# Around the last two attention tiles: queue order, maxima turn and output-layer lead changed in a post-norm block

**Profile.** How to read it: one execution, slowest core, us unless ns; L and a number is a source line. 1 busy time by engine, 2 the same in 40 slices (tenths; PEclk the granted TensorE clock), 3 DMA queues, 4 the chain that set the end, 5 groups by cost and what they waited for, 6 DMA issues and landing times.

```text
span 277.0 us, 4698 instructions
## 1 busy us (share of the span) xinstructions
PE 224.7 (81%) x1512; PEld 140.9 (51%) x1512; DVE 198.2 (72%) x711; ACT 156.5 (57%) x222; POOL 81.1 (29%) x169
## 2 busy tenths in 40 slices
PE   1999999899978999998998789945976976886340
PEld 1888888567745444444444344422443854454220
DVE  2466723455579799999999899973668499544973
ACT  5357844600007688887887678853591355434662
POOL 3000000301023455555555455534766000101221
PEclk9999999999995699999999999995597999877996
DMA  5765133590005677777888787474510200011122
GB/s 183 234 203 179 28 123 77 108 156 4 0 15 105 118 136 139 141 136 141 169 174 168 159 147 128 70 232 169 166 62 2 76 1 2 0 38 38 44 94 92
DMA packets 13365, 29.47 MB, mean 106 GB/s; under 512 B 2845, under 2 KB 4125, under 8 KB 11805
## 3 DMA queue, kind: packets, MB, share of 16 engines
q1 hardware_dynamic: 13340, 29.17, 45.9%
HBM read 12.32 MB, written 2.20 MB: 52 GB/s over the span
## 4 chain that ended last, share of the span: by engine, by line
PE 29%; DVE 14%; SPq 9%; issue 7%; ACT 5%; DMA 5%; DVEq 0%
PE pv L482 9%; PE ring L464 6%; PE ring L529 6%; DVE masked_scores L794 5%; DMA qkr<-negrows 5%; PE ring L444 5%; SPq L301 4%; PE ring L568 2%; SPq L293 2%; SPq L285 1%; SPq L307 1%; DVE y L969 1%; DVE stat L941 1%; DVE z L918 1%; PE ring L541 1%
## 5 line engine op out<-in xcount | busy, mean ns | idle before, releaser
L794 DVE CUSTOM_DVE_ANT_0 masked_scores<-ring,causal 128x512 bf16<-128x512 f32 (+3 forms) x256 | 107.8, 486 | 5.6 <-PE ring L444 2.9
L643 ACT ACTIVATE probs<-ring 128x1024 f32<-128x1024 f32 x80 | 80.8, 1024 | 36.8 <-PE ring L464 35.4
L1076 POOL TENSOR_SCALAR_AFFINE_SELECT probs<-probs 128x512 f32<-128x512 f32 x64 | 40.7, 649 | 48.6 <-ACT probs L643 48.6
L482 PE MATMUL pv<-probs,v_ring 128*32 128x128 f32 (+3 forms) x512 | 48.8, 482 | 3.0 <-DVE pv_sb L852 3.0
L464 PE MATMUL ring<-qkr 51*128 51x512 f32 (+3 forms) x256 | 40.7, 376 | 12.6 <-DMA qkr<-negrows 7.0
L444 PE MATMUL ring<-qkr 48*128 48x512 f32 (+3 forms) x256 | 39.1, 363 | 6.9 <-ACT negrows L657 2.3
L464 PEld LDWEIGHTS ring<-qkr 51*128 51x128 f32 x256 | 22.9, 202 | 34.1 <-DVE rowmax L794 17.3
L444 PEld LDWEIGHTS ring<-qkr 48*128 48x128 f32 x256 | 23.1, 195 | 23.4 <-issue 15.4
L401 PE MATMUL ring<-x_hi,w_hi 128*128 128x512 f32 x56 | 22.6, 404 | 5.7 <-DVE x_lo L754 5.7
L482 PEld LDWEIGHTS pv<-probs,v_ring 128*32 128x32 f32 x512 | 13.0, 114 | 20.6 <-issue 16.2
L401 PE MATMUL ring<-x_lo,w_hi 128*128 128x512 f32 x56 | 22.3, 398 | 0.0
(11 more groups left out here) (115 smaller groups left out, 329.1 us busy)
## 6 DMA issues: line engine op xcount, KB each, us to landing
qkr<-slots SPq DMA_DIRECT2D x32, 384.0 KB, 6.2
raw<-in_xT SPq DMA_DIRECT2D x8, 256.0 KB, 3.7
xb<-in_x SPq DMA_DIRECT2D x2, 1024.0 KB, 6.9
out<-res SPq DMA_DIRECT2D x8, 256.0 KB, 2.0
late<-pv_sb SPq DMA_DIRECT2D x24, 64.0 KB, 5.6
late<-recips SPq DMA_DIRECT2D x6, 256.0 KB
raw<-in_WqT SPq DMA_DIRECT2D x4, 256.0 KB, 3.4
raw<-in_WkT SPq DMA_DIRECT2D x4, 256.0 KB, 3.2
```

The source lines that it names most:

```text
L482: mm = nc.tensor.matmul(pv[32 * q:32 * q + 32, j * P:L], v_ring[r2][:, b * KC + j, 32 * hh:32 * hh + 32], probs[r2][:, off:off + w], start ...
L643: nc.scalar.activation(o, ring[:, first:second + 1, :], ACT.Exp, scale=HD ** -0.5).then_inc(exp_done, 1)
L794: op = nc.vector.tensor_tensor_reduce(to, ring[:, s_banks(k, u)[hh], col:col + width], causal[:, L - width:L], 1.0, BIG, ALU.add, ALU.max, ...
L1076: nc.gpsimd.affine_select(out=v, in_=v, compare_op=ALU.is_ge, fill=0.0, base=0, pattern=[[0, S4], [1, P]], channel_multiplier=-1).then_inc ...
```

**Starting point.**

| what | value |
|---|---|
| time, median of 3 (lowest to highest) | 279.62 us (278.35 to 280.53) |
| profiled execution: its time, its span | 278.68 us, 277.0 us |
| PE busy, share of the span | 224.7 us, 81% |
| DVE busy | 198.2 us, 72% |
| ACT busy | 156.5 us, 57% |
| POOL busy | 81.1 us, 29% |
| chain that ended last | PE 29%, DVE 14%, SPq 9%, issue 7%, ACT 5%, DMA 5% |

**Reference program.**

```python
# x: (2, 512, 512) f32, 32 heads of 16, causal
q, k, v = (x @ W.T + b, split into heads, for Wq, Wk, Wv)
att = softmax(where(causal, q @ k.T / 4, -inf))
a = (att @ v) @ Wo.T + bo
x = layernorm(x + a)
s = max(max|x| per token, 1e-8) / 127
y = (round(x / s).int8 @ weight_q.T).int32 * s * weight_scale + bias
out = layernorm(x + y)
```

**Change tried.** SyncE puts the rows of tile 14 out ahead of the sums, the input rows `xb`, the integer weights and the output bias, and those loads go behind the rows of tile 15 and the last reciprocals. TensorE turns the maxima of tile 15 ahead of the first turned scores of tile 14, and ScalarE copies them ahead of that tile's exponentials. VectorE takes the copy of tile 14's product ahead of work on tokens, and moves parts of the scaling. GpSimd adds the output bias only after its last tile's masks. The output layer runs up to five token tiles ahead of the integer layer instead of four.

```diff
@@ SyncE
                 move_out(k - 4, r, KC - 2)
-                if r == 3:
-                    move_sums(KC - 2)
-                    load_x(0)
-                    sp.wait_ge(staged[3], 32 * KC)
-                    sp.dma_start(wf_words[:, :, :], WfT.rearrange("(k p) n -> p k n", p=P)).then_inc(late_loaded, 16)
-                    sp.dma_start(bo_all[:, :], bo.partition_broadcast(P)).then_inc(late_loaded, 16)
                 set_rows(k - 1, (r + 3) % 4)
                 if r == 2:
                     send(0, 2)
-                if r == 3:
-                    spread(0, 2)
+            move_sums(KC - 2)
+            spread(0, 2)
+            set_rows(NG - 1, 3)
             send(2, 3)
-            set_rows(NG - 1, 3)
             spread(2, 3)
+            sp.wait_ge(staged[3], 32 * KC)
+            sp.dma_start(bo_all[:, :], bo.partition_broadcast(P)).then_inc(late_loaded, 16)
+            load_x(0)
+            sp.dma_start(wf_words[:, :, :], WfT.rearrange("(k p) n -> p k n", p=P)).then_inc(late_loaded, 16)
             load_x(1)
@@ TensorE
+                if n == NG - 1:
+                    pe.wait_ge(exp_done, UNITS * (NG - 2) - 2)
                 wait_all(pe, (maxsplit, n + 1), (mt_copied, n))
                 nc.tensor.transpose(mt_of(n), maxparts[r2][:, :, :, :].rearrange("p h r x -> p (h r x)"),
...
-            step(NG, 0, 0, s=False, m=1)
+            step(NG, 0, 0, s=False, m=0)
...
             for t in range(NT):
                 transposes(t)
-                if t + 4 < NT:
-                    wait_pos(pe, z_done, t)
-                    out_proj(t + 4, PARTS_OF[1][:1])
-                    if t == 0:
-                        out_proj(t + 4, PARTS_OF[1][1:])
+                if t == 0:
+                    out_proj(4, PARTS_OF[1])
+                if t + 5 < NT:
+                    pe.wait_ge(z_done, t + 1)
+                    out_proj(t + 5, PARTS_OF[1][:1])
                 int_layer(t)
-                if 0 < t and t + 4 < NT:
-                    out_proj(t + 4, PARTS_OF[1][1:])
+                if t + 5 < NT:
+                    out_proj(t + 5, PARTS_OF[1][1:])
@@ ScalarE (copy_rows: what stood in step's "if m:")
-            step(NG, 0, 0, v=False, m=1)
+            copy_rows(NG, 0)
+            step(NG, 0, 0, v=False, m=0)
             step(NG + 1, 1, 0, v=False, m=0)
@@ VectorE
             reciprocals(2, 3)
-            for m in range(2):
-                scaled(m, 0)
             dve.wait_ge(wo_loaded, 16 * KC)
             for k in range(KC):
                 dve.wait_ge(hi_done, NC + k + 1)
                 nc.vector.tensor_tensor(wo_lo[k][:, :], wo_raw[k][:, :], wo_hi[:, k, :].bitcast(F32),
                                         ALU.subtract).then_inc(wo_done, 1)
+            for m in range(2):
+                scaled(m, 0)
             copy_pv(NG - 3)
             tokens(NG - 4)
             for m in range(2):
                 attn_hi0(m)
             for m in range(2):
                 attn_lo(m, 0)
+            copy_pv(NG - 2)
             scaled(2, 0)
             tokens(NG - 3)
             attn_hi0(2)
             attn_lo(2, 0)
-            copy_pv(NG - 2)
-            for m in range(KC - 1):
-                scaled(m, 1)
+            scaled(0, 1)
             copy_pv(NG - 1)
             tokens(NG - 2)
             tokens(NG - 1)
+            for m in range(1, KC - 1):
+                scaled(m, 1)
@@ GpSimd
-            for t in range(2):
-                with_output_bias(t)
             step(NG, 0, 0, m=False)
-            for t in range(2, 4):
-                with_output_bias(t)
             step(NG + 1, 1, 0, m=False)
             NT = T // P
-            for t in range(4, NT):
+            for t in range(NT):
                 with_output_bias(t)
```

More of the change, by code:

```diff
@@ L644, in exps, with copy_rows @@
                                      scale=HD ** -0.5).then_inc(exp_done, 1)
+            def copy_rows(k, r):
+                act.wait_ge(mt_ready, k)
+                wait_pos(act, rows_set[(r + 1) % 4], 8 * (k - r) + (32 if r == 3 else 0))
+                nc.scalar.activation(negrows[(k - 1) % 2][:, :], mt_of(k - 1), ACT.Copy, scale=-1.0).then_inc(mt_copied, 1)
             def step(k, r, M, t=True, v=True, m=2):
@@ L652, in step @@
                 if m:
-                    act.wait_ge(mt_ready, k)
-                    wait_pos(act, rows_set[(r + 1) % 4], 8 * (k - r) + (32 if r == 3 else 0))
-                    nc.scalar.activation(negrows[(k - 1) % 2][:, :], mt_of(k - 1), ACT.Copy, scale=-1.0).then_inc(mt_copied, 1)
+                    copy_rows(k, r)
                 if t:
```

**Estimate beforehand.** It took idle engines on the path to set the end, at the turn to the last two tiles and in the token-tile loop: 3.8 + 2 + 2.5 + 9 - 1 = 16.3 us off, predicted 263.0 us, range 258.0 to 269.0.

**Outcome.** Change in run time: -5.3%.

| what | before | after |
|---|---|---|
| time, median (lowest to highest) | 278.99 us (277.15 to 280.53), 4 executions | 263.77 us (262.77 to 266.41), 4 executions |
| ratio, 95% interval | | 0.9472 (0.9376 to 0.9568) |
| profiled execution: its span | 277.0 us | 264.7 us, at 266.41 us the longest of the four |

Executions of one kernel differ by up to 3.4% with the clock that TensorE is granted (the kernel before took 275.73 us at a mean granted clock of 0.948 and 285.14 at 0.901), so a median of a few executions can carry some us of it.

What follows compares the result with a forecast made beforehand.

Steps and rivals of the forecast that it cites:

- The lead, 9 us forecast: Loop over token tiles: with the output layer five tiles ahead, 9 of 10.4 us of residual waits would go.
- the three waits that it read: Residuals waiting for the output layer: 2.86 us for tile 5, 3.80 for tile 6, tile 7 taken like tile 6.
- The rows of tile 14, 3.8 us for the start and 2 for the clock: Turn to the last two tiles: rows issued first start TensorE 3.8 us sooner; shorter idle lifts the clock, about 2 us.
- That the turn placed ahead helps: Start of tile 14: with tile 15's maxima turned ahead of the scores, their split, ready at 184.96, ends last.
- The copy of tile 14's product, 2.5 us: Last two tiles: copying ahead of the tokens removes most of TensorE's 3.04 us wait, 2.5 us.
- One us off for the bias additions: Before the output layer: eight GpSimd bias additions in a row fall on VectorE's work, taking 1 us off the gain.
- The way to the other side: Late loads: additions and late rows could stall until input rows are in, about 283 us; slower by over 1% 0.03.
- both stretches: The turn to the last two tiles and the loop over token tiles, each with an engine idle on the path.

**Why the prediction held, and what stood behind it.**

The forecast was 263.0 us in 258 to 269; 263.77 us were measured (ratio 0.947, interval 0.938 to 0.957). The main cause is the output layer's lead of five token tiles: with the old lead of four put back alone the kernel took 273.5 us instead of 263.8, and its residuals waited 8.85 us for the output layer again. The second is the order of DMA issues around tile 14. Distances below run from the end of the last row maxima (tile 15's) on VectorE, since the traces differ ahead of that moment.

- **The lead, 9 us forecast: right.** The argument was that a round of 8.1 us held only 4.3 us of VectorE's own work, and that two rounds for one turn of the chain free it; the three waits that it read add up to 10.46 us, not 10.4. From the residual of token tile 4 to that of tile 7 the time fell from 23.23 to 12.96 us, 10.27 off, and a round is now 4.4 us. What the argument did not name is the clock: rounds with the old lead took 6.5 us where TensorE was granted full clock and 8.1 where it was granted 0.79, and in the three rounds after it was 1.00 throughout. So about 2.1 us a round are the chain of waits, as argued, and about 1.6 came with the clock.
- **The rows of tile 14, 3.8 us for the start and 2 for the clock: right in these traces.** Tile 14's turned scores begin 1.40 us behind the last maxima instead of 5.05 (3.65 off), and 1.99 us came off between there and tile 13's tokens. With SyncE's old order put back alone, scores began after 4.61 us, the granted clock stood at 0.50, the lower level (1.2 GHz), over the next 9 us, and the distance from the last maxima to the end was 79.76 us instead of 73.37. The Trainium skill, "TensorE: Matmul & The Clock Gate", section "HAM oscillation — how this bites in real kernels", tells of a kernel in which waits on DMAs bring the lower clock back again and again; the trace agrees, 0.52 behind the 5.43 us wait before.
- **That the turn placed ahead helps: not shown.** The forecast named the split of tile 15's maxima as what ends last now, and so it was: TensorE stands idle for 1.66 us until their turn. With the old place of the turn put back, scores began 0.10 us behind the last maxima, the last tile's rows were still in time, and 260.84 us were measured (0.934 of before on its chip, by the medians). The kernel after gave 263.77 us at first and 263.44 on another chip, so that run is not shown to be faster; but the early turn was not needed.
- **The copy of tile 14's product, 2.5 us: the term that was mis-sized.** The prediction read it as most of the 3.04 us in which TensorE waits for it. The stretch from tile 13's tokens to tile 14's shrank by 4.79 us, because the 32 products behind the wait also ran at full clock (2.36 us instead of 4.05). Yet the copy's place is not the cause by itself. Put back behind the token work in the kernel after, it cost 1.2 us in that stretch and nothing that the time shows (264.12 us). Moved alone in the kernel before, it gained 4.8 us there, lost 4.0 us in the next stretch and 1.7 behind it, and the time was 0.998 (0.990 to 1.006) of before. Two other parts of the change decide what it is worth. One keeps GpSimd's bias additions away: before, they ran at once with the split that stands ahead of the copy on VectorE (a cast and the subtraction of what it rounded off), whose cast took 1.34 us and subtraction 1.63, against 0.42 and 0.69 without; that is 1.86 us, and TensorE's wait for the copy in its old place was 1.87 us longer with the additions than without (3.04 and 1.17). The late input loads, which the prediction counted only as a cost, hold the additions back; with SyncE's old order put back alone, the additions returned to this stretch, and with them 1.7 us between the tokens of tiles 14 and 15 (3.59 instead of 1.87). The other is the scaling: with the copy moved alone, three multiplications (4.04 us) stood ahead of the next copy, with the change one (1.77 us beside the additions), which matches the other 2.3 of the 4.0 us.
- **One us off for the bias additions: right.** They run from 210.45 to 221.58 us, and the stretch from residual 0 to residual 2 grew from 4.15 to 4.99 us; a subtraction in it took 1.53 us instead of 0.68:

```profile
210.45 11.13 POOL L1111 TENSOR_TENSOR xb<-xb,bo_all 128x512 f32<-128x512 f32 x8 [2.49 <-DMA wf_words<-in_WfT]
...
220.59 1.53 DVE L830 TENSOR_TENSOR late_r<-late,late_r 128x512 fp32r<-128x512 f32 x1
```

- **The way to the other side, late loads that stall both stretches: it did not come.** The additions waited 2.49 us for the loads, but no residual waited for them.
- **What the sum left out.** The terms made 16.3 us; behind the last maxima 19.7 came off, 2.3 more at the copy and 1.3 more at the lead. But the profiled execution after reached the last maxima 7.4 us later, in work that the change does not touch, so the spans differ by 12.3 us, and the medians by 15.2. Most of the 7.4 us are two spells of lower clock on TensorE; of 90 to 100 and of 160 to 170 us, before and then after:

```profile
90.00:100.00 10.00, 9.66 (x79) 4.25 (x77) 8.32 (x39) 7.00 (x9) 5.13 (x15) 0.79 0.64 120
160.00:170.00 10.00, 9.00 (x103) 4.65 (x103) 9.96 (x48) 8.15 (x11) 4.84 (x11) 1.00 0.66 113
...
90.00:100.00 10.00, 10.00 (x57) 4.89 (x61) 7.46 (x37) 5.76 (x7) 4.53 (x11) 0.50 0.45 84
160.00:170.00 10.00, 10.00 (x67) 4.95 (x65) 6.60 (x31) 5.79 (x7) 2.93 (x8) 0.52 0.66 121
```

In the first the clock had fallen near 84 us in both, behind waits of TensorE (1.53 and 0.72 us), and rose again some 8 us later after. Over the eight profiled executions the last maxima ended between 183.6 and 191.3 us. Whether the change has a part in it stays open. For it speaks that the three kernels with SyncE's old order are the three early ones (183.6 to 184.1) and the five with the new order the late ones (187.0 to 191.3), and that all five lose 2.6 to 2.9 us in the first spell. Against it speak that the reordered instructions run only from less than 5 us ahead of the last maxima on, and that the kernel before scatters as widely, 275.73 to 285.14 us over 17 executions. The five were 0.4 to 1.3 us behind the kernel before already at 54 us; why, the runs do not show. It bears on what SyncE's order is worth: 6.4 us by the distance to the end, but 2.9 by the medians (266.69 us with the old order put back). So the forecast hit the time closely in part by luck: terms that were too small met a loss that it did not have.

**What to carry to other kernels.**

When a loop's round is far longer than any engine's own work in it, count how many rounds the chain of waits needs for one turn; giving it one round more was worth 8 to 10 us here by the traces. Read a wait together with what runs beside the instructions that it waits for, and with what stands ahead of the next one: moving the one copy gained nothing while GpSimd slowed its neighbours and the scaling stood before the copy behind it. Lay two traces over one another at the last moment ahead of the change, since a difference of spans mixes in what was lost earlier (7.4 us here, most of it in spells of lower clock).

**What the runs showed of the hardware.**

- VectorE and GpSimd on SBUF at the same time: a 128x512 f32 cast took 0.42 us alone and 0.88 (the copy moved alone) to 1.34 (before) beside GpSimd's additions, a two-input subtraction 0.69 and 1.12 to 1.80 (1.63 before, 1.53 after; 1.12 with the old place of the turn, 1.80 with the old place of the copy); the copy from PSUM kept 0.68 to 0.69 us in both. The Trainium skill, "SBUF — State Buffer", section "Who interferes with whom", has casts that meet its conditions and instructions with two SBUF inputs contend with GpSimd, and one that reads SBUF at most once outside those modes not; the trace agrees in all three.
- An idle time of 1.66 us on TensorE, ahead of the turn of the last maxima, was followed by the lower clock in two executions of the kernel after (0.65 over 7 us in the second) and by full clock (1.00) in the two kernels that put back the old lead or the old place of the copy, at the same instructions; it cost about 2 us to tile 13's tokens (15.5 us behind the last maxima against 13.1 and 13.6). What tells the two apart the runs do not show.
